# Another layout of the packed edges, fused packing and unpacking, and casts on ScalarE, in a graph layer with routed experts

## The diff under test

The packed words get another layout: the weight's sign and upper bits are no longer split over both words, and bit 14 of the second word is always set, so that the column needs no addition of one. Packing takes 7 operations in place of 13, some of them fused, and unpacking 7 in place of 13. The three casts to pairs of bf16 (`hi4`, `weight`, `hi`) run on VectorE for the first 104 columns (two rounds) only; ScalarE does the other 1,557. `features` has no zero row at index 0 any more; an empty slot of a list reads node 0 with weight 0.

```diff
-    NOBUCKET = 127
+    NOBUCKET, NODES, EARLY = 127, 1 << 14, 2 * RC
...
-        features = nc.dram_tensor("features", [N + 1, D], f32, kind="Internal").ap()
+        features = nc.dram_tensor("features", [N, D], f32, kind="Internal").ap()
...
+        part0, part1 = (z.rearrange("p c b -> p (c b)").bitcast(i32)[:, 0:COLS + 1] for z in oh)
...
-            sp.dma_start(features[0:1, :], zeros[0:1, :]).then_inc(s_cleared, 16)
...
-            pool.wait_ge(s_cleared, 16 * 3)
+            pool.wait_ge(s_cleared, 16 * 2)
...
-            v.tensor_single_scalar(word0[:, 0:n], src_raw, 9, ALU.arith_shift_right)
+            step(v.tensor_single_scalar(word0[:, 0:n], src_raw, 9, ALU.arith_shift_right))
+            dve.sem_inc(s_digits, 1)
+            v.tensor_copy(hi4[:, 0:EARLY, :], word0[:, 0:EARLY, None].broadcast_to([P, EARLY, 2]))
             step(v.tensor_scalar(spare[:, 0:n], src_raw, 7, DIGITS - 1, ALU.arith_shift_right, ALU.bitwise_and))
-            v.tensor_copy(hi4[:, 0:n, :], word0[:, 0:n, None].broadcast_to([P, n, 2]))
+            v.tensor_scalar(shift[:, 0:n], spare[:, 0:n], 6.0, None, ALU.mult)
             step(v.tensor_scalar(word1[:, 0:n], spare[:, 0:n], 6.0, 127.0, ALU.mult, ALU.add))
-            v.tensor_scalar(shift[:, 0:n], spare[:, 0:n], 6.0, None, ALU.mult)
             step(v.tensor_single_scalar(word1[:, 0:n], word1[:, 0:n], 23, ALU.logical_shift_left))
-            step(v.tensor_copy(weight[:, 0:n, :], words_f[1][:, 0:n, None].broadcast_to([P, n, 2])))
+            dve.sem_inc(s_digits, 1)
+            v.tensor_copy(weight[:, 0:EARLY, :], words_f[1][:, 0:EARLY, None].broadcast_to([P, EARLY, 2]))
+            step(v.tensor_single_scalar(spare[:, 0:n], src_raw, 7, ALU.arith_shift_right))
+            dve.sem_inc(s_digits, 1)
+            v.tensor_copy(hi[:, 0:EARLY, :], spare[:, 0:EARLY, None].broadcast_to([P, EARLY, 2]))
...
-            v.tensor_single_scalar(spare[:, 0:n], src_raw, 7, ALU.arith_shift_right)
...
-            step(v.tensor_copy(hi[:, 0:n, :], spare[:, 0:n, None].broadcast_to([P, n, 2])))
...
-            def encode(done, src_, dst_, w_, out0, out1, t):
-
-                done(v.tensor_scalar(t, dst_, 1.0, None, ALU.add))
-                v.tensor_scalar(out1, t, 0x1FFF, 0x20002000, ALU.bitwise_and, ALU.bitwise_or)
-                done(v.tensor_scalar(t, t, 3, 0x10000, ALU.logical_shift_left, ALU.bitwise_and))
-                done(v.tensor_tensor(out1, out1, t, ALU.bitwise_or))
-                done(v.tensor_scalar(t, src_, P - 1, 17, ALU.bitwise_and, ALU.logical_shift_left))
-                done(v.tensor_tensor(out1, out1, t, ALU.bitwise_or))
-                done(v.tensor_scalar(t, w_, 2, 0x1F000000, ALU.logical_shift_right, ALU.bitwise_and))
-                done(v.tensor_tensor(out1, out1, t, ALU.bitwise_or))
-                v.tensor_scalar(out0, w_, 0x1FFF, 0x20002000, ALU.bitwise_and, ALU.bitwise_or)
-                done(v.tensor_scalar(t, w_, 3, 0x1FFF0000, ALU.logical_shift_left, ALU.bitwise_and))
-                done(v.tensor_tensor(out0, out0, t, ALU.bitwise_or))
-                done(v.tensor_scalar(t, w_, 31, 31, ALU.logical_shift_right, ALU.logical_shift_left))
-                done(v.tensor_tensor(out0, out0, t, ALU.bitwise_or))
+            def encode(done, src_, dst_, w_, out0, out1, t0, t1):
+
+                v.tensor_scalar(t0, src_, P - 1, 16, ALU.bitwise_and, ALU.logical_shift_left)
+                v.tensor_scalar(t1, w_, 3, 0x1F800000, ALU.logical_shift_right, ALU.bitwise_and)
+                done(v.tensor_scalar(out0, w_, 3, 0x1FFF0000, ALU.logical_shift_left, ALU.bitwise_and))
+                v.scalar_tensor_tensor(out1, dst_, NODES | 0x20000000, t0, ALU.bitwise_or, ALU.bitwise_or)
+                done(v.scalar_tensor_tensor(out0, w_, 0x1FFF, out0, ALU.bitwise_and, ALU.bitwise_or))
+                v.tensor_tensor(out1, out1, t1, ALU.bitwise_or)
+                done(v.tensor_single_scalar(out0, out0, 0x20002000, ALU.bitwise_or))
 
             dve.wait_ge(s_edge_ld, 16 * 4)
-            encode(step, src_raw, dst_raw, w_raw.bitcast(i32), word0[:, 0:n], word1[:, 0:n], spare[:, 0:n])
+            dve.wait_ge(s_spread, 2)
+            encode(step, src_raw, dst_raw, w_raw.bitcast(i32), word0[:, 0:n], word1[:, 0:n], part0, part1)
...
             sort_round(0, 0, True, False, True)
+            dve.wait_ge(s_spread, 3)
             sort_round(1, 1, False, False, True)
...
-                v.tensor_scalar(col, r1, 0x1FFF, None, ALU.bitwise_and)
-                step(v.tensor_scalar(t, r1, 3, 0x2000, ALU.logical_shift_right, ALU.bitwise_and))
-                step(v.tensor_tensor(col, col, t, ALU.bitwise_or))
-                v.tensor_scalar(col, col, float(N), None, ALU.min)
-                step(v.tensor_scalar(t, r1, 17, P - 1, ALU.logical_shift_right, ALU.bitwise_and))
+                v.tensor_single_scalar(col, r1, NODES - 1, ALU.bitwise_and)
+                v.tensor_scalar(w, r0, 3, 0x3FFE000, ALU.logical_shift_right, ALU.bitwise_and)
+                step(v.tensor_scalar(t, r1, 16, P - 1, ALU.logical_shift_right, ALU.bitwise_and))
                 v.tensor_copy(row, t)
-                step(v.tensor_scalar(w, r0, 0x1FFF, None, ALU.bitwise_and))
-                step(v.tensor_scalar(t, r0, 3, 0x3FFE000, ALU.logical_shift_right, ALU.bitwise_and))
-                step(v.tensor_tensor(w, w, t, ALU.bitwise_or))
-                step(v.tensor_scalar(t, r1, 2, 0x7C000000, ALU.logical_shift_left, ALU.bitwise_and))
-                step(v.tensor_tensor(w, w, t, ALU.bitwise_or))
-                step(v.tensor_scalar(t, r0, 31, 31, ALU.logical_shift_right, ALU.logical_shift_left))
+                step(v.scalar_tensor_tensor(w, r0, 0x1FFF, w, ALU.bitwise_and, ALU.bitwise_or))
+                step(v.tensor_scalar(t, r1, 23, 26, ALU.logical_shift_right, ALU.logical_shift_left))
                 step(v.tensor_tensor(w, w, t, ALU.bitwise_or))
                 dve.sem_inc(s_split, 1)
...
+            rest = COLS + 1 - EARLY
+            for k, (wide, digits) in enumerate(((hi4, word0), (weight, words_f[1]), (hi, spare))):
+                act.wait_ge(s_digits, k + 1)
+                a.activation(wide[:, EARLY:COLS + 1, :], digits[:, EARLY:COLS + 1, None].broadcast_to([P, rest, 2]),
+                             ACT.Copy).then_inc(s_spread, 1)
```

More of the change, by code:

```diff
@@ L99, in gnn_moe @@
     assert ROUNDS % 2 == 0 and 0 < TAIL < P
-    NOBUCKET = 127
+    NOBUCKET, NODES, EARLY = 127, 1 << 14, 2 * RC
+    assert N <= NODES - 2 * P
     DIGITS = 4
@@ L214, in gnn_moe @@
         st = sb("st", [P, 8])
-        (c_src, c_dst, c_edge, c_wide, c_same, c_feat, c_sum, c_row, c_node, c_one, c_word0, c_word1, c_spare) = carve(
-            U[:, 9100:9100 + 1400], [
+        (c_src, c_dst, c_edge, c_wide, c_same, c_feat, c_sum, c_row, c_node, c_one, c_word0, c_word1, c_spare,
+         c_spare2) = carve(U[:, 10200:10200 + 1500], [
             ((1,), i32), ((1,), i32), ((2,), f32), ((P,), f32), ((P,), f32), ((D,), f32), ((D,), f32), ((TILES,), i32),
-            ((TILES,), i32), ((TILES,), f32), ((TILES,), i32), ((TILES,), i32), ((TILES,), i32)])
+            ((TILES,), i32), ((TILES,), f32), ((TILES,), i32), ((TILES,), i32), ((TILES,), i32), ((TILES,), i32)])
         flag, over_sum = sb("flag", [1, 1], i32), sb("over_sum", [1, 1])
@@ L252, in gnn_moe @@
         s_dve, s_pool = sem("s_dve"), sem("s_pool")
-        (s_ready, s_eq4, s_ohp, s_before, s_prod, s_word_f, s_word, s_digit_up, s_digit, s_slot_of, s_oh, s_at, s_m1, s_m, s_main, s_lists,
+        (s_ready, s_digits, s_spread, s_eq4, s_ohp, s_before, s_prod, s_word_f, s_word, s_digit_up, s_digit, s_slot_of, s_oh, s_at, s_m1, s_m, s_main, s_lists,
          s_room) = map(sem, (
-             "s_ready s_eq4 s_ohp s_before s_prod s_word_f s_word s_digit_up s_digit s_slot_of s_oh s_at s_m1 s_m s_main s_lists "
+             "s_ready s_digits s_spread s_eq4 s_ohp s_before s_prod s_word_f s_word s_digit_up s_digit s_slot_of s_oh s_at s_m1 s_m s_main s_lists "
              "s_room").split())
@@ L292, in gnn_moe @@
         x_rounds = x.rearrange("(t p) d -> p t d", p=R0)
-        feat_rounds = features[1:N + 1, :].rearrange("(t p) d -> p t d", p=R0)
+        feat_rounds = features[0:N, :].rearrange("(t p) d -> p t d", p=R0)
         list_words = edge_lists.bitcast(i32).rearrange("r w -> (r w)").rearrange("(t p w) -> p t w", t=TILES, p=P)
@@ L394, in _ @@
                 sp.wait_ge(s_column_st, 16 * (COLS + 1))
-                sp.dma_start(features[1:N + 1, :], sums[0:N, :]).then_inc(s_sums_copied, 16)
+                sp.dma_start(features[0:N, :], sums[0:N, :]).then_inc(s_sums_copied, 16)
             def load_up(g):
@@ L828, in column @@
                 v.tensor_copy(c_src[:, :], src_raw[:, bass.ds(c, 1)])
-                v.tensor_scalar(c_dst[:, :], dst_raw[:, bass.ds(c, 1)], 1.0, None, ALU.add)
+                v.tensor_copy(c_dst[:, :], dst_raw[:, bass.ds(c, 1)])
                 v.tensor_copy(c_edge[:, 1:2], w_raw[:, bass.ds(c, 1)])
```

(3 more changed lines are left out.)

## The program it belongs to

```python
x = x + segment_sum(edge_weight[:, None] * (layernorm(x) @ W)[dst], src, 12500) + b
xn = layernorm(layernorm(x)) * gamma + beta
top_vals, top_idx = top_k(xn @ Wr + br, 2)            # of 8 experts
w = softmax(top_vals)
x = x + sum(w[e] * (gelu(xn @ W1[e] + b1[e]) @ W2[e] + b2[e]) for e in top_idx)
```

## Where the time went without the edit

| what | before |
|---|---|
| time, median of 3 (lowest to highest) | 3494.19 us (3493.97 to 3501.36) |
| profiled execution, its own time and its span | 3492.59 us, 3490.8 us |
| busy: TensorE, VectorE, ScalarE, GpSimd | 75%, 49%, 18%, 67% |
| mean granted TensorE clock | 0.87 |
| chain that ended last, by engine | GpSimd 57%, issue 25%, VectorE 10%, TensorE 4%, DMA 3% |
| of it the gathers, `L579` | 51% |
| idle before the gathers, 1,862 of them | 573.6 us, of which "issue" 566.9 us |
| expert matmuls `L1405` and `L1418`, 2,464 each | 560.0 us and 575.5 us busy |

### Its profile

One profiled execution on the slowest core, in us unless ns is written; L12 is line 12 of the kernel. 1 busy time (PEld: TensorE's weight loads), 2 busy tenths in 40 slices (PEclk: granted clock), 3 DMA queues, 4 the chain that ended last, 5 costly groups with the idle time before them and its releaser, 6 DMA issues.

```text
span 3490.8 us, 44013 instructions
## 1 busy us (share of the span) xinstructions
PE 2604.0 (75%) x13818; PEld 2240.2 (64%) x13818; DVE 1719.1 (49%) x4378; ACT 644.2 (18%) x1608; POOL 2339.8 (67%) x2396
## 2 busy tenths in 40 slices
PE   4888872544458787398885888859885998998785
PEld 3777771433346676287774777648774887877664
DVE  9999994333323435234452444524443345353344
ACT  1444420000011111021121111212111121122111
POOL 1333336777777777777777777777777777776555
PEclk8999985767678888699997999879997999999998
DMA  3555613333365655466654666547764776778988
GB/s 100 180 175 173 196 36 91 116 116 116 111 189 178 188 179 158 142 216 204 197 172 148 213 206 214 157 153 225 221 195 153 220 247 199 230 232 261 318 276 264
DMA packets 447747, 642.71 MB, mean 184 GB/s; under 512 B 71356, under 2 KB 343827, under 8 KB 447555
## 3 DMA queue, kind: packets, MB, share of 16 engines
q0 software_dynamic: 112288, 299.43, 28.6%
q1 hardware_dynamic: 280629, 287.82, 26.0%
q10 hardware_dynamic: 54638, 53.18, 4.5%
HBM read 489.49 MB, written 150.71 MB: 183 GB/s over the span
## 4 chain that ended last, share of the span: by engine, by line
POOL 57%; issue 25%; DVE 10%; PE 4%; DMA 3%; SPq 1%; ACT 0%; DVEq 0%; POOLq 0%; ACTq 0%
POOL U L579 51%; POOL expert_in L591 5%; PE ps L1418 3%; DVE U L784 2%; DMA U<-in_b_cols 2%; DVE U L776 1%; DVE U L1044 1%; PE ps L1405 1%; DVE small L727 1%; DVE U L687 1%; DVE U L746 1%; DVE U L782 0%; DVE U L751 0%; POOL U L619 0%; DVE U L763 0%
## 5 line engine op out<-in xcount | busy, mean ns | idle before, releaser
L579 POOL DMA_INDIRECT U<-features,U x1862 | 1798.3, 966 | 573.6 <-issue 566.9
L1363 PE MATMUL ps<-U 128*128 128x256 f32 x3724 | 965.2, 424 | 622.6 <-DMA U<-features,U 622.6
L1363 PEld LDWEIGHTS ps<-U 128*128 128x128 f32 x3724 | 797.5, 216 | 777.7 <-DMA U<-features,U 595.1
L1418 PE MATMUL ps<-U 128*128 128x256 f32 x2464 | 575.5, 387 | 12.2 <-ACT U L1204 12.2
L1405 PE MATMUL ps<-U 128*128 128x256 f32 x2464 | 560.0, 380 | 6.1 <-DVE U L940 5.9
L1418 PEld LDWEIGHTS ps<-U 128*128 128x128 f32 x2464 | 465.3, 194 | 80.9 <-ACT U L1204 18.3
L1405 PEld LDWEIGHTS ps<-U 128*128 128x128 f32 x2464 | 466.2, 190 | 77.0 <-DVE U L940 11.5
L887 DVE TENSOR_SCALAR U<-iota_row,U 128x128 f32<-128x128 f32 x1862 | 487.6, 368 | 14.4 <-PE ps L1363 13.0
L1204 ACT ACTIVATE U<-ps,U 128x256 f32<-128x256 f32 x616 | 258.4, 471 | 1196.6 <-PE ps L1405 1196.6
L940 DVE COPY U<-ps 128x512 f32<-128x512 f32 x154 | 106.5, 692 | 724.9 <-PE ps L1252 724.6
L533 POOL DMA_INDIRECT edge_lists<-listed,list_at x128 | 160.6, 1255 | 380.0 <-issue 219.6
(11 more groups left out here) (161 smaller groups left out, 1814.8 us busy)
## 6 DMA issues: line engine op xcount, KB each, us to landing
U<-in_W SPq DMA_DIRECT2D x230, 512.0 KB, 4.2
expert_in<-zeros SPq DMA_DIRECT2D x77, 512.0 KB, 6.4
U<-expert_in SPq DMA_DIRECT2D x154, 256.0 KB
expert_out<-U ACTq DMA_DIRECT2D x154, 256.0 KB, 4.7
U<-features,U POOLq DMA_INDIRECT x1862
U<-in_b SPq DMA_DIRECT2D x115, 128.0 KB, 4.9
residual<-U SPq DMA_DIRECT2D x49, 256.0 KB, 5.0
U<-residual SPq DMA_DIRECT2D x49, 256.0 KB, 6.6
```

Source lines behind the costliest of these rows:

```text
L579: q.indirect_dma_start(out=gathered[:, s * CPT + c, :], out_offset=None, in_=features[:, :], in_offset=bass.IndirectOffsetOnAxis(ap=src_ro ...
L1363: last = mm(ps[:, AGG + s, 0:D], onehot_w[:, s * CPT + c, :], gathered[:, s * CPT + c, :], start=(c == 0), stop=(c == CPT - 1))
L1418: last = mm(ps[:, YB, j * D:(j + 1) * D], hT[:, k, j * P:(j + 1) * P], W2g[:, KH * h + k, :], start=(k == 0), stop=(k == KH - 1))
```

## Expected

VectorE was taken to bound the start through sorting, then GpSimd's gathers to lead the chain of waits. Savings of 17.8 + 1.3 + 4.5 = 23.6 us gave 3471 us, range 3462 to 3481 us.

## Measured

Run time went down by 0.77%.

| what | before | after |
|---|---|---|
| time, median of 4 (lowest to highest) | 3497.78 us (3493.97 to 3501.98) | 3470.94 us (3467.57 to 3474.39) |
| ratio to before, 95% interval | | 0.9923 [0.9904, 0.9942] |
| profiled execution, span | 3490.8 us | 3465.8 us |
| mean granted TensorE clock | 0.87 | 0.872 |
| busy: VectorE, ScalarE, GpSimd | 1719.1, 644.2, 2339.8 us | 1692.6, 653.8, 2336.6 us |

What follows compares the result with a forecast made beforehand.

Steps and rivals of the forecast that it cites:

- The casts: Before the first sorting round: three casts of 3.6 us leave VectorE for ScalarE, about 0.3 us of each stays: -9.9 us.
- The packing: Encoding on VectorE before sorting: 13 operations (17.7 us) become seven (9.8 us), fused ones costing as plain: -7.9 us.
- The first decoding: First four tiles' decoding, straight ahead of the gathers: seven operations for thirteen save about 1.3 us of 2.8.
- The second decoding: Beside GpSimd's gathers, 560.4 to 578.4 us: eight gathers lost some 9.5 us; halving the decoding gives back about 4.5 us.
- The way of the decodings' gain to the end: From the gathers on: all the gain is on the path, as issues mostly follow one another without slack.
- The sum: Whole kernel: 17.8 us ahead of sorting, 1.3 and 4.5 us from the decodings, 23.6 us in all, hence 3471 us.
- The zero row: Gathers: dropping the row changes no count of gathers, since padded slots read node 0 with weight 0.
- The way to a slower end: TensorE-bound tail: granted clock falls a hundredth or two; 3% on expert matmuls is 34 us, about 3505 us; slower 0.03.
- While VectorE decodes: Gathers beside the second decoding: issue takes up to 2.9 us, against 0.95 with VectorE quiet; half the decoding, half the loss.

## Review

### Why the prediction was right

The kernel is 0.77% faster (ratio 0.9923, 95% interval 0.9904 to 0.9942), 3470.94 us where 3471 were forecast. The main cause is the shorter work of VectorE ahead of sorting: the first sorting round begins 18.1 us earlier. The sorting behind it is VectorE's own (it is busy for 477 of 486 us, before and after) and ends 18.2 us earlier, and the gathers that lead the chain of waits start 19.9 us earlier, most of that difference by the shorter first decoding. With the casts and the longer packing alone put back on VectorE, the ratio rose to 0.9977 [0.9967, 0.9988], 0.54% or about 19 us of the gain; with the decodings lengthened too, to 0.9992 [0.9983, 1.0002], which is the time of before. The run with the first of these edits took 3486.86 us; on the same chip the changed kernel took 3466.96 us, 19.9 us less, with casts added that held no gather up.

- The casts. 9.9 us were forecast from three casts of 3.61 us and a guess of 0.3 us for what stays; packing began 9.74 us earlier, and the casts that stay took 0.27 us each. ScalarE did its first two casts by about 14 us, and packing, which has to wait for them, began at 17.25 us.
- The packing. 7.9 us were forecast, by 1.89 us for an operation with two tensors, fused or not, and 1.03 us for one with one. It was 8.34 us (17.84 to 9.50 us). A fused operation took 1.88 to 1.89 us. The forecast counted no gain from the order of the operations: the old packing made VectorE wait for the result ahead behind 11 of its 13 operations, the new one behind three of seven, and without such a wait the next operation began some 0.09 us before the end of the one ahead (at 18.18 us, against 17.25 + 1.02), with one some 0.03 us behind it. That makes up the 0.4 us.
- The first decoding. 1.3 us were forecast; from its first operation to the first gather it went from 3.12 to 1.63 us, 1.5 us.
- The second decoding. VectorE's consumers don't wait for it there, but GpSimd's gathers run beside it and were seen to stretch from 0.95 to 2.9 us. 4.5 us were forecast from half of the 9.5 us that they lost; from the first to the seventeenth gather it was 29.72 us before and 25.57 after, 4.15 us. Lengthening this decoding by 20 us of operations with one tensor, or with two, cost the gathers 9.1 and 7.2 us by the thirtieth, and at the last of the 1,862 they were still 9.7 and 6.2 us late. So the link is shown and not only read from two coinciding times.
- The way of the decodings' gain to the end. The prediction put all of it on the path; this is not shown. With the work ahead of sorting put back, the kernels with short and with long decodings stood 5.2 us apart at the seventeenth gather and 0.2 us apart at the last, and their ratios, 0.9977 and 0.9992, have intervals that overlap.
- The sum. 23.6 us were forecast. The lead was 24.0 us at the seventeenth gather, 21.1 at the last, 25.0 at the end of the profiled span and 26.8 by the medians, whose interval (20 to 34 us) holds the forecast. Between the seventeenth and the last gather single executions drifted by up to 3.4 us against the changed kernel, and from the last gather to the end the eight profiled ones took 340.7 to 348.6 us (347.0 before, 343.0 after), in no order that follows the edits. So a few us of the sum can't be told from scatter. That the median met the forecast to 0.1 us is luck: runs of the changed kernel lie between 3467.57 and 3474.39 us, and the kernel before, taken beside them, had a median of 3497.78 us where the forecast counted from 3494.19.
- The zero row. No gain was counted for it. With VectorE's work put back and the zero row gone, at most 0.17% was left, so it is worth less than 6 us, and none is shown.
- The way to a slower end, a lower granted clock of TensorE in the expert work, didn't come about: the mean over the span was 0.87 before and 0.872 after, and the 4,928 expert matmuls took 1135.5 and 1136.3 us busy. Its price was set somewhat high: one or two hundredths of 0.87 are 1.1 to 2.3%, not 3%.

One idea in the reasoning was too broad. "While VectorE decodes" was taken as the condition for slow gathers, with the loss in proportion to its time. The runs show that the form decides: 19.5 us of casts over an odd number of columns cost the gathers nothing, 10.2 us of the same casts over an even number cost 7.0 us. The forecast of this term came out because the shorter decoding has the same kinds of operation as the longer one: 9.5 us were lost in 18.0 us of decoding before, 5.3 us in 9.3 us after.

### What to carry to other kernels

Here 18 us saved ahead of a stage that the same engine keeps busy, and of a chain of issues without slack, came out as about 19 us at the end, with some 8 us of uncertainty. So look for the first operations of the kernel that stand back to back on the engine that leads, and price them by their rows. To see a gain of a few us, compare the times of the same instruction along the chain, the last one of it too, since the end of the kernel scatters by more. Where GpSimd issues indirect DMAs on the critical path, an operation of VectorE beside it that nobody waits for can still hold them up (by 9.5 us in the kernel before): look at the issue durations in that stretch, and at the form of the operation, before moving or shortening it. Check large casts from one column to a pair for the number of columns in each partition: here one column less made it 3.90 us in place of 2.05.

### What the runs showed of the hardware

- A cast from one column to a pair of bf16 took 3.61 us over 1,661 columns and 3.90 us over 1,785, but 2.05 us over 1,786. The Trainium skill, VectorE: DVE Perf Modes, What auto-detection actually checks, gives the condition: the two-port mode at double rate needs the outermost dimensions of source and destination both even, or equal; the traces agree, if the destination, which has no gaps, counts as one dimension of twice the length. By the rate of the even casts three casts over 1,662 columns would take about 5.7 us instead of 10.8, an estimate; that wasn't tried ahead of sorting.
- GpSimd's issue of a gather waited for operations of VectorE of two kinds. Beside operations with one tensor at about double the rate of the odd casts (1,786 elements in 1.09 us, and the even casts with 3,572 in 2.05 us, against 3,570 in 3.90) a gather got through once in two operations (1.95 us, or 3.81 us with the even casts), beside operations with two tensors once in each (1.75 us), and beside the odd casts it took 0.95 us, as alone. In the changed kernel a gather ended at 546.83 us (545.00 + 1.83), 0.12 us behind the end of the operation that it met (545.62 + 1.09 = 546.71). The Trainium skill, SBUF — State Buffer, Who interferes with whom, tells of a lock on ports that VectorE and GpSimd share, taken by VectorE's two-port modes and, against GpSimd's reads, by operations with two SBUF inputs; the four runs with operations added behind the second decoding agree with it. The same section infers that `tensor_tensor` leaves the making of descriptors for GpSimd's DMAs alone; here the measurement differs, as ten of them cost the gathers 7.2 us.
- ScalarE cast to 3,114 elements a partition, from int32 to bf16, in 2.80 us, where VectorE, in its slow form, took 3.61 us for 3,322.
